# A two-layer decoder on one core: the parts of TensorE's steps are put in an order that keeps the tiling of its array

## The diff under test

1. A function gives the tiling or tilings of each step, another walks through the list of steps and turns a two-part step around where the tiling in force is that of its second part. A turned step does its second part first, with the accumulation flags exchanged.
2. In S of layer 1's causal attention, two groups of four mask matmuls (2 x 128 and 128 columns) become one group of four with 384 columns.
3. In T of layer 1, the four shift matmuls of 256 columns become two of 512; in T of layer 0's cross attention, eight half-width matmuls become four full-width ones, for the shift and for the scores.
4. N of the wide attentions writes all 128 columns of the array (four matmuls for the causal one, two in place of four for the cross attention) from a zero-padded copy of the peaks.
5. TURNS1, TURNS3 and both AHEAD lists are replaced.
6. Small set-up work on VectorE moves from the start to the time between the phases (masks, a second selector, a memset), and some weights share buffers.

```diff
-AHEAD1, AHEAD3 = (36, 31, 0, 0), (43, 46, 4, 4)
+AHEAD1, AHEAD3 = (33, 26, 0, 0), (27, 13, 4, 4)
...
+def turned(steps):
+
+    out, now = set(), None
+    for step in 2 * [step for step, _ in steps]:
+        own = tilings(step)
+        if len(own) == 2:
+            own = own[::-1] if now == own[1] else own
+            (out.add if own != tilings(step) else out.discard)(step)
+        now = own[-1] if own else now
+    return out
...
                 if a is L1:
-
-                    for n, q0 in enumerate((128, 0)):
-                        for u in range(2):
-                            r = slice(64 * u, 64 * u + 64)
-                            mm(banks[:, u, 256 * n:256 * n + 256], qb[s][r, which, q0:q0 + 128], kb[s][r, which, :],
-                               start=(n == 0), stop=False, skip_group_check=True)
-                    for u in range(2):
-                        for w in range(2):
-                            r, o = rows64(w ^ u), rows64(w)
-                            diagonal = banks[o, u, 128:384].rearrange("p (n k) -> p n k", n=2)
-                            mm(diagonal, ident_add[r, r], tri_s[r, 2 * u, :].unsqueeze(1).to_broadcast([64, 2, 128]),
-                               start=False, stop=False, skip_group_check=True)
-                    for u in range(2):
-                        for w in range(2):
-                            r, o = rows64(w ^ u), rows64(w)
-                            last = mm(banks[o, u, 384:512], ident_add[r, r], full_mask[r, :].to_broadcast([64, 128]),
-                                      start=False, stop=True, skip_group_check=True)
+                    for part in (1, 0) if turned else (0, 1):
+                        if part == 0:
+
+                            for n, q0 in enumerate((128, 0)):
+                                for u in range(2):
+                                    r = rows64(u)
+                                    last = mm(banks[:, u, 256 * n:256 * n + 256], qb[s][r, which, q0:q0 + 128],
+                                              kb[s][r, which, :], start=(n == 0 and not turned), stop=(n == 1 and turned),
+                                              skip_group_check=True)
+                        else:
+                            for u in range(2):
+                                for w in range(2):
+                                    r, o = rows64(w ^ u), rows64(w)
+                                    last = mm(banks[o, u, 128:512], ident_add[r, r], masks[r, u, :],
+                                              start=turned, stop=not turned, skip_group_check=True)
...
-                if a.big:
+                if a is L1:
+
+                    for j in range(2):
+                        for t in range(2):
+                            last = mm(bank[:, 256 * j + 128 * t:256 * j + 128 * t + 128], peak_w[s][:, 1 - t, j, :],
+                                      neg_ident[:, :], start=True, stop=True)
...
+                        else:
+                            for u in range(2):
+                                r = rows64(u)
+                                mm(banks[:, u, :], (sel_m if ktile else sel_h)[r, g, :], flat(shift[s][r, :, :]),
+                                   start=not turned, stop=False, skip_group_check=True)
```

More of the change, by code:

```diff
@@ L165, in fills, with tilings @@
     return ["M"]
+def tilings(step):
+    kind, a = step[0], step[1]
+    narrow = not isinstance(a, Attn) or not a.big
+    if kind in ("C", "CK", "D", "L", "RN", "RL", "Z", "Y"):
+        return ()
+    if kind in ("S", "T") and a in (L0, L1):
+        return ((32, 128), (32, 32)) if narrow else ((64, 128), (64, 64))
+    if kind in ("S", "T") and a is L1X:
+        return ((64, 128),) if kind == "S" else ((64, 64),)
+    if kind == "T" or kind == "S" and a is L1F:
+        return ((32, 128),)
+    if kind == "P":
+        return {L1: ((128, 64), (128, 32)), L1X: ((64, 64), (128, 32)), L0X: ((128, 64),)}.get(a, ((128, 32),))
+    if kind == "N" and narrow:
+        return ((128, 32),)
+    if kind == "R3":
+        return ((64, 64),)
+    if kind == "R2" or (kind, a) in (("V", L1X), ("W", L1F)):
+        return ((128, 64),)
+    return ((128, 128),)
+def turned(steps):
[7 more added lines that the diff above has]
+    return out
 class Ledger:
@@ L404, in carry_wait @@
             eng.sem_inc(passed, 1)
+        turned_steps = {tag: turned(steps) for tag, steps in plan.items()}
         ledger = {tag: Ledger(tag, steps) for tag, steps in plan.items()}
@@ L577, in tensor_step @@
                 pe.wait_ge(*v.may_fill(step))
+                turned = step in turned_steps[v.tag]
+                if turned:
+                    carry_wait(pe)
                 if a is L1:
[L580 to L595 removed]
+                    for part in (1, 0) if turned else (0, 1):
[12 more added lines that the diff above has]
+                                              start=turned, stop=not turned, skip_group_check=True)
                 elif a is L1X:
@@ L608, in tensor_step @@
                     jp, part = which
[L609 to L614, removed]
-                        else:
[L616 to L620, removed]
@@ L621, in tensor_step @@
-                    if a is L0:
-                        n, c = (4, 0) if part == "low" else (2, 128)
-                        for w in range(4):
-                            for jj in range(2):
[L625 to L629, removed]
+                    if a is L1F:
+                        heads, keys, q0 = slice(0, 2), slice(0, 256), 128 * part
+                    elif part == "low":
+                        heads, keys, q0 = slice(0, 4), slice(0, 128), 0
+                    else:
+                        heads, keys, q0 = slice(0, 2) if part == "high0" else slice(2, 4), slice(0, 256), 128
@@ new lines, in tensor_step @@
+                    for masking in () if a is L1F else (True, False) if turned else (False, True):
+                        if masking:
+                            n, c = (4, 0) if part == "low" else (2, 128)
+                            for w in range(4):
+                                for jj in range(2):
+                                    r, o = rows32(w ^ jj), rows32(w)
+                                    diagonal = banks[o, jj, :].rearrange("p (i k) -> p i k", i=n)[:, :, c:c + 128]
+                                    last = mm(diagonal, ident_inf[r, r],
+                                              tri_s[r, jj, :].unsqueeze(1).to_broadcast([32, n, 128]),
+                                              start=turned, stop=not turned, skip_group_check=True)
+                        else:
+                            for jj in range(2):
+                                r = rows32(2 * jp + jj)
+                                last = mm(banks[:, jj, :].rearrange("p (i k) -> p i k", i=heads.stop - heads.start),
+                                          qb[s][r, 0, q0:q0 + 128], kb[s][r, heads, keys], start=not turned, stop=turned,
+                                          skip_group_check=True)
@@ L630, in tensor_step @@
+                    if a is L1F:
+                        for jj in range(2):
+                            r = rows32(2 * jp + jj)
+                            last = mm(banks[:, jj, :].rearrange("p (i k) -> p i k", i=2), qb[s][r, 0, q0:q0 + 128],
+                                      kb[s][r, heads, keys], start=True, stop=True, skip_group_check=True)
                 last.then_inc(v.full(step), 1)
@@ L634, in tensor_step @@
                 pe.wait_ge(*v.may_fill(step))
-                if a.big:
+                if a is L1:
[3 more added lines that the diff above has]
+                                      neg_ident[:, :], start=True, stop=True)
+                elif a is L1X:
                     for t in range(2):
[L637 to L640, removed]
+                        last = mm(bank[:, t * 128:(t + 1) * 128], peak_w[s][:, t, 0, :], neg_ident[:, :],
+                                  start=True, stop=True)
                 else:
@@ L654, in tensor_step @@
                 banks = v.pair(step)
+                turned = step in turned_steps[v.tag]
+                if turned and a is L1:
+                    carry_wait(pe)
                 if a is L1:
                     ktile = step[4]
[L657 to L673, removed]
+                    for masking in (True, False) if turned else (False, True):
+                        if masking:
+                            for u in range(2):
+                                for w in range(2):
+                                    r, o = rows64(w ^ u), rows64(w)
+                                    diagonal = banks[o, u, :].rearrange("p (j q) -> p j q", j=2)[
+                                        :, :, 128 * ktile:128 * ktile + 128]
+                                    last = mm(diagonal, ident_add[r, r],
+                                              tri_t[r, 2 * u, :].unsqueeze(1).to_broadcast([64, 2, 128]),
```

(183 more changed lines are left out.)

73 lines of the change are left out of this document (20 added, 53 removed).

## What the kernel has to compute

```python
# layer 0
x = ln(x + causal_attention(x, heads=16, dh=8))         # mask: -inf above the diagonal
x = ln(x + cross_attention(x, ctx, heads=8, dh=16))     # ctx: 16 x 64 x 96
x = ln(x + moe(x, experts=64, top=6, cap=64) + shared_mlp(x))
# layer 1
x = ln(x + causal_attention(x, heads=16, dh=64))        # mask: -10000 above the diagonal
x = ln(x + cross_attention(x, ctx, heads=16, dh=64))
x = ln(x + nested_attention(layernorm(x), heads=8))     # four widths 128, 64, 32, 16
```

## Baseline

| | before |
|---|---|
| time, median of 3 | 2057.07 us (2051.96 to 2062.38) |
| profiled execution | 2060.27 us, span 2058.4 us |
| TensorE busy | 1738.5 us, 84% of the span |
| VectorE / ScalarE / GpSimd busy | 1115.8 / 895.8 / 235.3 us |
| chain that ended last | TensorE 62%, issue 15%, VectorE 10%, ScalarE 8% |
| phase 1, 90 to 780 us | TensorE busy 530.26 of 690 us, granted clock 0.87 |
| phase 3, 930 to 2058 us | TensorE busy 1020.61 of 1128 us, granted clock 0.94 |

### Profiler output for the unedited kernel

The page is one execution under the profiler, slowest core; times in us unless marked ns, Lnnn a source line. Parts: engine busy times, 40 slices in busy tenths (PEclk is TensorE's granted clock), DMA queues, the critical chain, the costliest instruction groups (busy, mean ns, idle before and its releaser), DMA issues.

```text
span 2058.4 us, 49789 instructions
## 1 busy us (share of the span) xinstructions
PE 1738.5 (84%) x20216; PEld 1115.2 (54%) x20216; DVE 1115.8 (54%) x2297; ACT 895.8 (44%) x1641; POOL 235.3 (11%) x392
## 2 busy tenths in 40 slices
PE   3787777777769499799799889989989979988995
PEld 1444443443468356556556646655655655664663
DVE  5567776675564443652562573364365357257344
ACT  2445443543322244453553454544445355345453
POOL 0000010100046200100100010010010010001001
PEclk9989998996679799899899989989989989998997
DMA  7300000000075500000000010010000000000000
GB/s 280 132 22 24 24 24 9 21 25 15 8 155 82 170 1 4 19 25 4 14 29 3 3 42 3 3 39 4 4 19 25 4 13 30 3 3 6 2 2 6
DMA packets 51278, 66.74 MB, mean 32 GB/s; under 512 B 6599, under 2 KB 41905, under 8 KB 50243
## 3 DMA queue, kind: packets, MB, share of 16 engines
q1 hardware_dynamic: 47971, 60.23, 9.0%
q0 software_dynamic: 2560, 3.46, 1.8%
q10 hardware_dynamic: 576, 0.39, 0.1%
HBM read 41.73 MB, written 24.12 MB: 32 GB/s over the span
## 4 chain that ended last, share of the span: by engine, by line
PE 62%; issue 15%; DVE 10%; ACT 8%; DMA 2%; POOL 2%; SPq 0%; ACTq 0%; DVEq 0%; POOLq 0%
PE psum L753 6%; PE psum L665 5%; PE psum L526 5%; DVE peak L1147 5%; PE psum L868 5%; PE psum L718 4%; ACT prob L1024 4%; PE psum L766 3%; PE psum L551 3%; PE psum L539 3%; PE psum L821 2%; PE psum L660 2%; PE psum L583 2%; PE psum L714 2%; PE psum L618 2%
## 5 line engine op out<-in xcount | busy, mean ns | idle before, releaser
L1024 ACT ACTIVATE prob<-psum 128x1024 f32<-128x1024 f32 (+2 forms) x384 | 340.0, 916 | 342.8 <-PE psum L672 185.0
L1147 DVE TENSOR_REDUCE peak<-psum 128x4 bf16<-128x1024 f32 (+2 forms) x304 | 363.7, 1221 | 207.0 <-PE psum L594 132.8
L1317 POOL TENSOR_TENSOR rstd<-moments,eps 128x2 f32<-128x2 f32 x80 | 16.3, 204 | 1367.5 <-DVE moments L1065 1367.5
L526 PE MATMUL psum<-xt,w_late 128*128 128x256 f32 x512 | 133.4, 399 | 14.8 <-issue 9.5
L868 PE MATMUL psum<-w_late,qt 128*128 128x128 f32 x1024 | 132.9, 290 | 0.7
L665 PE MATMUL psum<-qt,kt 64*128 64x256 f32 x1024 | 131.7, 376 | 0.0
L868 PEld LDWEIGHTS psum<-w_late,qt 128*128 128x128 f32 x1024 | 128.0, 205 | 6.5 <-issue 3.2
L1154 DVE RECIPROCAL rsum<-psum 128x128 f32<-128x128 f32 x32 | 30.6, 956 | 180.5 <-PE psum L766 159.0
L753 PE MATMUL psum<-prob,v_big 128*64 128x256 f32 x1024 | 124.6, 385 | 0.0
L618 PE MATMUL psum<-kb,qb 32*128 32x512 bf16 x320 | 71.8, 445 | 51.1 <-DVE peak L1147 20.6
L526 PEld LDWEIGHTS psum<-xt,w_late 128*128 128x128 f32 x512 | 90.6, 191 | 39.4 <-issue 14.7
(11 more groups left out here) (254 smaller groups left out, 3107.1 us busy)
## 6 DMA issues: line engine op xcount, KB each, us to landing
zd<-kx SPq DMA_DIRECT2D x24, 512.0 KB, 5.2
union<-zd SPq DMA_DIRECT2D x16, 768.0 KB, 4.6
xg<-union SPq DMA_DIRECT2D x16, 192.0 KB, 2.0
w_late<-in_w1T SPq DMA_DIRECT2D x1, 2816.0 KB, 12.8
kt<-in_w2T SPq DMA_DIRECT2D x4, 704.0 KB
union<-in_x SPq DMA_DIRECT2D x16, 128.0 KB, 2.2
union<-in_xT SPq DMA_DIRECT2D x16, 128.0 KB, 2.2
xtd<-x_out SPq DMA_DIRECT2D x16, 128.0 KB, 1.8
```

Of the source, the lines that this page charges most:

```text
L526: last = mm(bank[:, j * 256:(j + 1) * 256], w[:, c * 128:(c + 1) * 128], x, start=True, stop=True)
L1024: nc.scalar.activation(prob[s][:, slot + 2 * i:slot + 2 * i + 2, 0:n], v.pair(step, i)[:, :, 0:n], ACT.Exp, scale=a.scale).then_inc(v.free ...
L1147: nc.vector.tensor_reduce(dst, src, axis=AX.X, op=ALU.max).then_inc(v.free(step), 1)
```

## Forecast, written ahead of the run

TensorE was taken to bound phase 3, where most of the change acts. Switches 23 us, masks 7 and peaks with layer 0's cross attention perhaps 3 made 33 us, about 30 remaining: 2027 us, range 1990 to 2055.

## On the chip

Slower: a run takes 0.6% more time than it did.

| | before | after |
|---|---|---|
| time, median of 34 runs each | 2059.76 us (2033.51 to 2094.35) | 2061.38 us (2053.07 to 2071.57) |
| ratio to before, 95% interval | | 1.006 (1.0042 to 1.0078) |
| profiled span | 2058.4 us | 2064.9 us |
| TensorE busy | 1738.5 us | 1739.8 us |
| TensorE idle | 319.9 us | 325.1 us |

What follows compares the result with a forecast made beforehand.

Steps and rivals of the forecast that it cites:

- 33 us forecast: TensorE's time over the whole kernel: the sum of all predicted savings, of which about 30 us were to reach the end.
- That a change of tiling costs 0.10 us: TensorE's matmul groups: a switch of tiling costs about 0.10 us, read from mask and bf16 matmul groups.
- About 230 changes fewer, 23 us: Two-part steps, 512 in all: 40 to 50% find a neighbour with the same pair of tilings and save one switch.
- Merged masks bring 7 us: Mask groups of S: one group in place of two saves 0.03 to 0.08 us for 128 steps, 4 to 10 us.
- The new order's waits are zero: Both phases: the new order may shorten or lengthen TensorE's waits, taken as zero in the sum.
- The rival that the prediction named: S, T or P closer to what feeds them: idle grows 67 us, 2091 us; slower by over 0.5% given 0.08.
- Phase 1 busy 530.26 of 690 us: Phase 1: TensorE's busy time, 160 us idle; part of its saving goes back to waits for ScalarE and VectorE.

## Review

### Why the prediction was wrong

**The main cause.** The change removed 23 to 28 us of TensorE's work, of 33 us forecast, and the new order of the steps cost as much again. Put alone on the kernel before, the new order took 2111.0 us (ratio 1.028, 1.020 to 1.037) against 2059.8. Of these 51 us, 25 came from where the code of phase 3's loop happened to lie: 40 idle instructions ahead of it brought 2086.4. In the changed kernel 16.5 us hang on one place: the new order closes the loop of phase 3 behind a T step (one that computes scores by key rows), whose small matmuls leave 1.3 us of queued work while the jump back takes 3.9 us. TensorE stands still for 3.1 us at each jump, where it stood for 1.6 us before, and a stretch at the lower clock follows. With the same cyclic order and the loop closed behind an output projection (2.06 us still to run) the kernel took 2044.9 us in place of 2061.4.

**That a change of tiling costs 0.10 us** was right. In the changed kernel eight float matmuls of T took 0.957 us before a change of tiling and 0.863 us before a group of the same tiling. The Trainium skill, TensorEngine Tiling (Array Packing), section Key Properties, has it that changing the tiling mode drains the engine; by that rule the difference between these two is the price of a drain, and the trace agrees with 0.094 us.

**About 230 changes fewer, 23 us**, from 40 to 50% of the two-part steps that save one each: the size was right, the way to it was not. Only 16 of the 64 two-part steps of an iteration are turned, 25%, 4 of 20 in phase 1 and 12 of 44 in phase 3. But each saves 1.6 changes of tiling: in the traces the turned steps alone make 208 changes fewer over the whole kernel (1742 to 1534). The new order alone makes 28 fewer (1810 to 1782), the merged parts and the peaks by the whole array 40. Together that is 276, at 0.095 us 26 us. That two misses met in about the forecast sum is luck. What the turned steps are worth was measured: with no step turned, and the rest as in the changed kernel, it took 2087.0 us in place of 2061.4.

**Merged masks bring 7 us**: wrong. Two groups of 256 and 128 columns took 0.133 + 0.156 us, one of 384 columns 0.287 us. A group had no cost of its own to save; the columns set the time. The new order without and with the merged parts, both with one stand of 2.5 to 2.8 us at the jump, took 2086.4 and 2087.0 us (ratios 1.0142 and 1.0137, on two chips): together the merges, the peaks by the whole array and the full-width tiles brought nothing that shows.

**The new order's waits are zero**: this is the step that failed, together with the clock below. TensorE's idle time in an iteration of phase 3 went from 13.6 to 15.3 us, and most of that growth is the stand at the jump, 1.6 us before and 3.1 after. The rival that the prediction named, steps closer to what feeds them, was the smaller part. Counted from jump to jump, TensorE waited for VectorE 6.5 us in an iteration of phase 3 before and 8.4 after, for ScalarE 5.2 and 3.8: 0.5 us more in all. With the new order alone and the 40 idle instructions the two were 9.5 and 4.2, 2.0 us more than before, or 14 us over seven iterations, so the rival holds in part, far below the 67 us named with it. The stand itself was already in the trace of before, at 1.5 to 1.7 us "<-issue" in each iteration, and was passed over; the view of waits has it in one row with two longer stands of phase 1:

```profile
PE psum L526 <- issue: 18.9, 8, 4.9
```

**TensorE's clock** was left out of the sum, a term put at nothing without a reason. The granted clock fell from 0.921 to 0.911, which cost 24 to 30 us, about what the removed work had saved. Part of it follows the stand (16 matmuls in 2.71 us in place of 1.88), part sits in phase 1, where most iterations took 61.5 us at a clock of 0.97 before and take 64.3 to 67.3 us at 0.82 to 0.92 after, with about the same idle time (14.1 us before, 13.2 to 14.6 after). The new order is not needed for that: with the old order and everything else changed, one iteration of phase 1 took 61.6 us at 0.97 and five took 64.1 to 65.6 us at 0.87 to 0.89, with TensorE's waits for ScalarE and VectorE as before (8.2 and 4.2 us per iteration against 8.3 and 4.3). What brings the clock down in phase 1 was not tried and stays open. Its cost hardly shows in the loop of phase 1 as a whole, 454.0 us before and 450.1 after, because two iterations in the trace of before had long jumps of 4.7 and 5.0 us and lasted 25 us more than the others. Seven iterations of 61.5 us would be 430.

**Phase 1 busy 530.26 of 690 us** was also misread: that stretch held the experts and the start of phase 3. The last jump of phase 1's loop lies at 548 us. It changed no term of the sum, only the idle time of 160 us that went into the price of the rival.

With the old order and everything else changed the kernel took 2076.3 us, and with 40 idle instructions ahead of phase 3 as well 2048.4, or 0.4% under before (0.0 to 0.7%): 8.4 us less work (1622.9 to 1614.5), as 18 changes of tiling fewer per iteration should bring 14. So the part of the change that works is worth about 8 to 11 us in the old order and 22 to 26 in the new one. What stays of the new order's own cost, once the loop's edge is moved, is about 11 us, by the kernel's 2044.9 us against the 2034 that 26 us of saved work would give. How it splits between phase 1's clock and phase 3's waits is open.

### What to carry to other kernels

Where a loop's code has to be loaded anew at each pass, the place of the loop's edge is part of the schedule: close it behind long queued matmuls. Before believing a few per cent from a reordering or a smaller loop body, look at the rows "<-issue" at the jump in both kernels and shift the code by some idle instructions; here that alone moved two kernels by 25 and 28 us. And compare TensorE's work with the clock taken out, not busy time alone, which stayed at 1739 us here while 23 to 28 us of work went away.

### What the runs showed of the hardware

- A taken jump back in phase 3 occupied TensorE's sequencer for 3.3 to 4.0 us, in all eight traces; packets of 16,384 bytes on the instruction queue fall into that time. The Trainium skill, Runtime: NRT & Kernel Launch, section Instruction fetch mechanics, says that a taken branch whose target isn't in the window of loaded pages forces a DMA fetch of the target page first, and gives blocks of 16 KiB. The traces agree: the packets have that size, each of the 48 taken jumps of phase 3 ends 1.3 to 1.5 us after the first packet requested behind the branch has ended, and phase 1's jumps, in iterations without a packet, take 0.21 to 0.25 us. A packet took 0.9 to 1.6 us, and with it varies the length of a jump.
- A second wait for code can follow. It came a few matmuls later as a stand of 1.9 to 2.5 us in one kernel, and ahead of the first matmul in another, 5.2 to 6.1 us in all; at all 12 jumps it ended 1.2 to 1.7 us after the second packet. The 40 idle instructions took it away in both. That the jump's target lay near the end of a block is inferred and not shown: the traces give no addresses.
- TensorE had 2.0 to 2.1 us of float matmuls of 128 columns still to run when the branch began, with 32 or 40 of them ahead of it. So 2 us was the most that any step ahead of the edge hid here.
- Of 34 runs of the changed kernel, the fastest took 2053.07 us at a mean clock of 0.921 and the slowest 2071.57 us at 0.905: 18.5 us for 0.016 of clock, with the same program.
- The kernel before spread over 61 us (2033.51 to 2094.35), the changed one over 18.5. Two iterations of phase 1 with jumps of 4.7 and 5.0 us, in one trace of before and in none of the other seven, come with 9 packets of code each and may be why; no run tested it.
